# Graph attention layer, steps of a round in another order on TensorE, ScalarE and VectorE

## The diff under test

The lists of three engines are permuted, and some steps move by one graph. TensorE puts the destination row of graph g at the head of round g, where it was that of g+1 at the end of the round. ScalarE normalizes graph g-3 and adds the source end of graph g before it copies the high part, the end columns and takes the exponentials. VectorE begins with the masked maximum of graph g, copies the transposed probabilities early, and has the residual sum and the statistics of graph g-2 together near the end of the round. Two waits are added that the new order needs for the reused `src_recip`. GpSimd and the queue of transfers keep their lists.

```diff
                 def step(g):                      # TensorE
+                    if g.has(0):
+                        dst_rows(g)
+                    if g.has(2):
+                        self.pe_transpose_x(pe, g + 2)
                     if g.has(-1):
                         transpose_probs(g + -1)
-                    if g.has(2):
-                        self.pe_transpose_x(pe, g + 2)
                     if g.has(1):
                         wh(g + 1)
                     if g.has(-1):
                         weighted_sum(g + -1)
-                    if g.has(1):
-                        dst_rows(g + 1)
...
                 def step(g):                      # ScalarE
                     if g.has(0):
                         wh_copy(g)
+                    if g.has(-3):
+                        self.act_normalize(act, g + -3)
+                    if g.has(0):
+                        source_sum(g)
                     if g.has(2):
                         self.act_xt_high(act, g + 2, S["wh_ps"])
+                    if g.has(1):
+                        e_ends_copy(g + 1)
                     if g.has(0):
                         exps(g)
-                    if g.has(1):
-                        e_ends_copy(g + 1)
-                    if g.has(-3):
-                        self.act_normalize(act, g + -3)
-                    if g.has(1):
-                        source_sum(g + 1)
...
                 def raw_recip(g):
                     dve.wait_ge(S["exp_ready"], g.count(1, 1))
+                    wait(dve, S["recip_ready"], g.count())
...
                 def guarded_recip(g):
                     dve.wait_ge(S["recip_raw"], g.count(1, 1))
+                    wait(dve, S["y_summed"], g.count())
...
                 def step(g):                      # VectorE
                     if g.has(0):
-                        source_max(g)
-                    if g.has(-2):
-                        y_sum(g + -2)
-                    if g.has(0):
-                        row_max(g)
-                        leaky(g)
-                        negated_max(g)
+                        masked_max(g)
                     if g.has(-1):
                         pt_copy(g + -1)
                         raw_recip(g + -1)
+                    if g.has(0):
+                        source_max(g)
+                        row_max(g)
+                    if g.has(0):
+                        leaky(g)
+                        negated_max(g)
                     if g.has(2):
                         self.dve_xt_low(dve, g + 2)
-                    if g.has(1):
-                        masked_max(g + 1)
+                    if g.has(-2):
+                        y_sum(g + -2)
+                        self.dve_stats(dve, g + -2)
                     if g.has(-1):
                         guarded_recip(g + -1)
-                    if g.has(-2):
-                        self.dve_stats(dve, g + -2)
```

## What the kernel has to compute

```python
Wh = jnp.einsum('bnd,de->bne', x, W)
e_src = jnp.einsum('bnd,d->bn', Wh, a_src)
e_dst = jnp.einsum('bnd,d->bn', Wh, a_dst)
logits = e_src[:, :, None] + e_dst[:, None, :]
logits = jnp.where(logits >= 0, logits, 0.2 * logits)
logits = jnp.where(mask, -jnp.inf, logits)      # mask: adj == 0
attn = jnp.nan_to_num(jax.nn.softmax(logits, axis=-1), nan=0.0)
x = _layernorm(x + jnp.einsum('bnm,bmd->bnd', attn, Wh))
```

## The kernel as it stood

| | |
|---|---|
| time, median of 3 (lowest to highest) | 1531.72 us (1528.83 to 1533.01) |
| profiled execution: time, span | 1530.75 us, 1528.9 us |
| whole kernel, busy: PE, DVE, ACT, POOL | 90%, 81%, 72%, 22% |
| window 880 to 900 us (this layer), busy: PE, DVE, ACT, POOL | 12.95, 13.38, 10.22, 4.28 us of 20 |
| granted TensorE clock there | 1.00 |
| low part of x (L417), mean of one | 0.68 us |
| batch norm statistics (L435), two instructions | 0.74 us |
| end of the aggregation (L443) to the end of the shift (L472), alternate rounds | 1.74 and 2.12 us |
| waits in 790 to 940 us: masked_max for dst_rows | 39.3 us in 21 |

### One profiled run, no edit

How to read it: one execution, slowest core, us unless ns; L and a number is a source line. 1 busy time by engine, 2 the same in 40 slices (tenths; PEclk the granted TensorE clock), 3 DMA queues, 4 the chain that set the end, 5 groups by cost and what they waited for, 6 DMA issues and landing times.

```text
span 1528.9 us, 40730 instructions
## 1 busy us (share of the span) xinstructions
PE 1374.0 (90%) x11640; PEld 1233.0 (81%) x11640; DVE 1240.9 (81%) x4289; ACT 1096.3 (72%) x3315; POOL 331.9 (22%) x658
## 2 busy tenths in 40 slices
PE   6999799999999999998576666599999999999996
PEld 5888688898898898987465555588988988988985
DVE  6888668988998998998466666389889889889887
ACT  3444478888888888887355555388888888888885
POOL 4555411211211211210012212211112112112110
PEclk8999999999999999999899999799999999999999
DMA  4333333333433433431112111233343334334331
GB/s 137 101 119 114 108 80 97 98 98 91 100 90 93 102 86 96 103 89 50 62 69 82 69 69 69 83 88 94 98 99 94 96 93 100 96 89 101 91 86 53
DMA packets 87599, 138.85 MB, mean 91 GB/s; under 512 B 18288, under 2 KB 38384, under 8 KB 87536
## 3 DMA queue, kind: packets, MB, share of 16 engines
q1 hardware_dynamic: 87536, 138.09, 33.4%
HBM read 12.20 MB, written 8.39 MB: 13 GB/s over the span
## 4 chain that ended last, share of the span: by engine, by line
PE 39%; DVE 7%; issue 4%; ACT 1%; DVEq 1%; DMA 0%; POOL 0%; POOLq 0%; ACTq 0%; SPq 0%
PE ps L236 12%; PE ps L744 8%; PE ps L734 8%; PE ps L1066 4%; PE ps L759 4%; DVE stats L435 1%; DVE probs L1143 1%; DVE probs_t L1198 1%; DVE probs_t L1152 1%; PE ps L404 1%; PE ps L773 1%; PE ps L1034 0%; DVE mean_var L443 0%; ACT probs L847 0%; DMA x_res<-y_out 0%
## 5 line engine op out<-in xcount | busy, mean ns | idle before, releaser
L847 ACT ACTIVATE probs<-probs,neg_max 128x256 f32<-128x256 f32 x1024 | 510.2, 502 | 58.5 <-DVE neg_max L925 55.3
L925 DVE CUSTOM_DVE_ANT_0 probs<-ps,mask 128x256 f32<-128x256 f32 x1024 | 391.0, 420 | 72.5 <-PE ps L734 68.2
L734 PE MATMUL ps<-k_mixed,qz 128*128 128x256 f32 x2048 | 347.3, 292 | 19.0 <-DMA x_res<-y_out 17.8
L744 PE MATMUL ps<-ident,probs 128*128 128x128 f32 x2048 | 315.1, 276 | 2.4 <-ACT probs L847 2.2
L734 PEld LDWEIGHTS ps<-k_mixed,qz 128*128 128x128 f32 x2048 | 280.9, 191 | 20.0 <-DMA x_res<-y_out 18.2
L744 PEld LDWEIGHTS ps<-ident,probs 128*128 128x128 f32 x2048 | 231.1, 140 | 58.0 <-issue 51.0
L855 ACT ACTIVATE probs_t<-ps 128x512 f32<-128x512 f32 x256 | 152.2, 594 | 121.6 <-PE ps L744 121.6
L933 DVE COPY probs_t<-ps 128x512 f32<-128x512 f32 x256 | 176.3, 689 | 42.0 <-PE ps L744 39.1
L847 ACT ACTIVATION_READ_ACCUMULATOR probs<-probs,neg_max 128x1 f32 x1024 | 195.6, 191 | 0.0
L683 POOL CAST k_mixed<-k_mixed 128x512 fp32r<-128x512 f32 x64 | 39.2, 612 | 650.1 <-ACT k_mixed L823 650.1
L759 PE MATMUL ps<-probs_t,v_sb 128*32 128x256 f32 x2048 | 137.0, 384 | 16.3 <-issue 11.2
(11 more groups left out here) (175 smaller groups left out, 3433.7 us busy)
## 6 DMA issues: line engine op xcount, KB each, us to landing
qz<-q_parts SPq DMA_DIRECT2D x256, 128.0 KB, 2.4
x_res<-y_out SPq DMA_DIRECT2D x96, 256.0 KB, 2.3
x_in<-x_res SPq DMA_DIRECT2D x96, 256.0 KB, 2.3
qz<-q_parts SPq DMA_DIRECT2D x256, 64.0 KB, 2.0
k_mixed<-k_low_sb SPq DMA_DIRECT2D x256, 64.0 KB, 2.0
x_in<-in_x SPq DMA_DIRECT2D x32, 256.0 KB, 2.7
out_y<-y_out SPq DMA_DIRECT2D x32, 256.0 KB, 2.2
x_res<-in_L_gnn_W SPq DMA_DIRECT2D x3, 256.0 KB, 5.0
```

The source lines that it names most:

```text
L734: last = nc.tensor.matmul(ps[:, BANK_S + h % 2, qt * N:(qt + 1) * N], qz[g.par][:, a, i, ot, qt * P:(qt + 1) * P], k_mixed[g.par][:, a % 2 ...
L744: last = nc.tensor.transpose(ps[:, BANK_PT + h % 2, kt * N + qt * P:kt * N + (qt + 1) * P], probs[:, h % 4, qt, kt * P:(kt + 1) * P], iden ...
L847: last = nc.scalar.activation(probs[:, h % 4, qt, :], probs[:, h % 4, qt, :], ACT.Exp, bias=neg_max[:, g.par, j:j + 1], scale=-1.0, accum_ ...
L925: last = nc.vector.tensor_tensor_reduce(probs[:, h % 4, qt, :], ps[:, BANK_S + h % 2, qt * N:(qt + 1) * N], mask[:, qt, :], -SCALE, HIGHES ...
```

## A guess before measuring

A new loop through ScalarE's early normalization was to bound the round: 7.10 us against 7.17 gives 2 us over 32 rounds. Allowing longer handoffs, about 7.2 us a round and 1532 us, 8 in 10 between 1524 and 1546.

## On the chip

New time over old: 0.9945, so faster.

With the new order the kernel takes 1522.17 us (median of 5, 1521.31 to 1523.60), the kernel before in the same job 1530.08 us; the ratio is 0.9945, 95% interval 0.9931 to 0.9960. It is faster by 8.4 us (0.0055 of 1530.08; the two medians lie 7.9 apart). The profiled execution took 1523.6 us with a span of 1521.8 us.

A forecast was written before the change was run, and what follows sets the result against it.

The forecast's parts named there:

- The steady round: Repeated round of the layer: the new loop's steps sum to 7.10 us, round put at about 7.2 against 7.17 before.
- the old loop: Loop before the change, masked maximum through copy, weighted sum and destination rows: taken apart, ending VectorE's 1.90 us idle per round.
- a new one: Loop through ScalarE's normalization of graph g-3, ahead of the source sum of g, needing VectorE's previous-round statistics: 7.10 us.
- The slower side, GpSimd at 2.12 us: GpSimd's part stays at every other round's 2.12 us, residual-sum issue stays: round 7.5 to 7.7, about 1545 us; slower 0.35.
- The residual sum's 0.24 us of issue: VectorE's residual sum: keeping this 0.24 us was part of the slower case, round 7.5 to 7.7 us.
- start, 0 forecast: Start of the layer: its loads hide the later masked maximum, so no change in time was counted.
- drain, 1 forecast: End of the layer: the drain changes by about a microsecond.
- rounds between, 2 us gained forecast: All 32 rounds counted alike: 7.10 against 7.17 us gives 0.07 x 32 = 2 us back.
- the later masked maximum: VectorE's masked maximum at the start of the layer: its coming later is hidden under the layer's loads.

## Afterwards

### Why the prediction was wrong

**The main cause.** The change made the kernel faster by 0.55% (8.4 us) because this layer got shorter at its two ends, the opening with the first rounds and the drain; the rounds between are as long as they were (14.34 us for two in both kernels; 28 rounds from one masked maximum to another take 199.74 us before and 199.69 after). With the new order in the last rounds alone the kernel took 0.9945 of before (0.9924 to 0.9965), with it in the opening and the first six rounds alone 0.9978 (0.9967 to 0.9988), at both ends 0.9922, and in the hardware loop alone 1.0013 (1.0003 to 1.0023). That the gain lies at the ends is shown by these runs; what makes each end shorter is read from the traces. In the first rounds TensorE no longer stands idle 1.74 us for ScalarE's copy of Wh, which stood behind the source sum and so behind the masked maximum: a round is 4.8 to 5.2 us there and was 6.2. In the drain the weighted sums no longer wait 4.01 and 2.35 us for VectorE's copy of the probabilities but 1.63 and 1.41, and TensorE's granted clock no longer falls there.

**The steady round: right.** I forecast that the old loop (weighted sum, destination rows, masked maximum, and on to the copy) opens, and that a new one closes: ScalarE's early normalization of graph g-3 needs the statistics at the end of VectorE's round before, and the source sum of graph g stands behind it. I put its sum at 7.10 us and the round at about 7.2; it is 7.17. In the rows: aggregation's end to the shift's end 1.72 us (1.74 forecast), handoff 0.12 (0.05), normalization 1.00 (0.98), source sum 0.89 (0.91), handoff 0.03 to 0.12 (0.05), leaky slope to the low part 0.68, low part 0.60, and from the residual sum's start to the aggregation's end 2.08 (0.88, 0.04, 0.75, 0.17 and 0.25 make 2.09). That it holds the round is shown by one more run: with the normalization moved back to the end of ScalarE's list the round fell to 5.63 us and the kernel to 1477.9 us, 54 us less than before. That the new loop comes out as long as the old round is a coincidence as far as the runs show: they share no cost that holds both. So the change is a large gain taken back by one step's place.

**The slower side, GpSimd at 2.12 us: did not come.** Before, the small negation of the mean took 0.58 or 0.59 us in every other steady round and 0.19 in the others. Where it was long, VectorE's leaky slope ran (891.43 to 892.11, with the negation from 891.58 to 892.17); after, the leaky slope comes once the shift is through, and the negation takes 0.19 us in all 29 rounds from 740 to 960 us. The residual sum's 0.24 us of issue is gone too, behind the 0.6 us of the low part.

**The ends: the step that failed.** The prediction multiplied a gain of 0.07 us by 32 rounds, let the loads hide the start, and gave the drain "about a microsecond". All 32 rounds were taken as steady. But the new loop needs a graph to normalize three rounds behind: it doesn't exist in the first rounds, and in the last ones VectorE's low part of x (0.68 us) is not on it (shifts 6.44 and 6.45 us apart, against 7.12). Mis-sized terms: start, 0 forecast, 6.67 us measured between the first transpose of x and the first shift (2.59 in the opening, 4.08 in the fill); drain, 1 forecast, 4.07 measured; rounds between, 2 us gained forecast, none measured (0.98 lost by the shift's mark, 0.05 gained by the masked maximum's, which shares out 4.59 and 5.12 to the ends). That the later masked maximum is hidden at the start is not contradicted, but the prediction left out what its going sets free: from the first transpose to the last residual sum of the attention layer it is 7.07 us before and 4.50 after, because the destination rows and masked maximum of graph 0 no longer stand, with 1.80 us of waiting, ahead of that sum, on which the start of the layer depends.

**What stays open.** It is open how much of the drain's gain is the clock. In the drain of before TensorE's granted clock was 0.66 in 955 to 960 and in 965 to 970 us and 0.71 in 970 to 975, behind idle stretches of 2.2, 4.0 and 2.35 us; after, it is 1.00 in every 5 us from 940 to 975. With transposes of the identity put into the first two of these gaps the kernel before took 0.9990 (0.9980 to 1.0000), 0 to 3 us less. In that run's trace the way from the masked maximum of graph 31 to the last shift is 1.77 us shorter, and its last sum was still slow; where the last sum ran at full clock, the way from its start to the last residual sum was 8.73 us instead of 10.38, 1.65 shorter. By these rows up to 3.4 of the 5.12 us that this way lost with the change can be the clock (an estimate from the two numbers), and the other 1.7 are the order by itself. Nor do the parts add up exactly: ends alone gain 11.9 us, the whole change 8.4 and the loop alone loses 2.0. The borders, where a kernel goes from one order to the other, have costs of their own (3.6 us at the one behind round 5), and in the kernels with the old order in the loop two rounds of it took 14.24 us instead of 14.34, for a reason that wasn't tested.

### What to carry to other kernels

Write down, for every engine, which graph each step of a round works on, and look for a way that leaves a list at its end and comes back near the head of another engine's list one round later: its sum is the round, whatever the busy shares say (VectorE was busy 13.55 of 20 us after the change, TensorE 14.68). Whether such a loop closes can hang on where one step stands: moving the normalization was worth some 44 us here (1477.9, one run, against 1522.2). And cost fill and drain as rounds of their own, without the waits on graphs that don't exist there; in this pipeline of 32 rounds they were the whole result. A step that frees a PSUM buffer for another engine should not stand behind a step that waits: that held TensorE idle for 1.74 us a round in the first rounds here.

### What the runs showed of the hardware

GpSimd's negation (two elements a partition) took 0.19 us, but 0.27 to 0.59 us in the kernel before where it began while VectorE's leaky slope ran, which reads two inputs from SBUF and took 0.69 us; it ended 0.04 to 0.06 us behind it each time. The residual sum, with one input in PSUM and one in SBUF, did not hold up GpSimd's power step (0.70 us with and without). The Trainium skill, "SBUF — State Buffer", section "Who interferes with whom", says that a VectorE instruction with two SBUF inputs contends with a GpSimd instruction that reads SBUF. The trace agrees with it in these rows:

```profile
891.43 0.68 DVE L1187 SCALAR_TENSOR_TENSOR probs<-probs 128x512 f32<-128x512 f32 x1
...
891.58 0.59 POOL L468 TENSOR_SCALAR neg_mean<-mean_var 128x2 f32<-128x2 f32 x1
```

They are of the kernel before. After, the leaky slope and GpSimd's steps no longer meet:

```profile
887.11 0.19 POOL L468 TENSOR_SCALAR neg_mean<-mean_var 128x2 f32<-128x2 f32 x1
```
